# Early tiles handing over to general tiles in a mixture-of-experts kernel: order of fetches, scatters, weight splits and copies

### What does this kernel compute?

```python
def _L0_cond_ref(x, weights, condition):
    W = weights[condition]
    return jnp.einsum('bct,bcd->bdt', x, W)

def _L0_ffn_ref(x, W_gate, b_gate, W_e, b_e):
    logits = x @ W_gate + b_gate
    _, top_idx = jax.lax.top_k(logits, TOP_K)
    y_all = jax.nn.relu(jnp.einsum('bsd,edh->bseh', x, W_e) + b_e)
    y = jnp.take_along_axis(y_all, top_idx[..., None], axis=2)
    return y.mean(axis=2)
x = x + _L0_ffn_ref(_L0_cond_ref(x, L0_cond_weights, itok_B_0_15), ...)
```

### What does the change do?

- GpSimd: the waits for the copies, the stored tiles and the new padding copy, and scatter 0, come before early fetch 6 instead of behind it; scatter 1 behind it; the fetches of tiles 7 and 8 follow one another; then scatters alternate with single fetches as far as scatter 4, and scatters 5 and 6 follow in a row.
- VectorE and ScalarE: the parts of tile 8 are made before the first half of expert 1's weights is split, and the loops start one tile later.
- The copies of x into out (1 MB each) are up to four in flight instead of two; three are issued before the first bias load. The 128 padding rows of out are filled by a copy of x behind them instead of zeros ahead of everything.
- The first stage: the last two weight chunks are split at token tiles 23 and 26 instead of 24 and 28, early tile 0 is transposed at token tile 28 instead of 30 and its low part made at 29, the gate's weight blocks are built at token tile 4 instead of 2, and TensorE waits for them behind token tile 5 instead of 4. The schedule is computed before part(5), and the share of tile 5 is issued later.

```diff
--- before.py
+++ after.py
@@ -202,7 +202,7 @@
         s_yout = [sem(f"s_yout{i}") for i in range(G)]
         s_raw0 = [sem(f"s_raw0{i}") for i in range(RAW)]
         s_raw = [sem(f"s_raw{i}") for i in range(RAW)]
-        s_copy = [sem(f"s_copy{i}") for i in range(2)]
+        s_copy = [sem(f"s_copy{i}") for i in range(G)]
         s_sc = [sem(f"s_sc{i}") for i in range(NG)]
         s_first = [sem(f"s_first{i}") for i in range(EARLY)]
         s_yx = [sem(f"s_yx{i}") for i in range(2)]
@@ -210,7 +210,7 @@
         s_yg = [sem(f"s_yg{i}") for i in range(2)]
         s_cw, s_gw, s_gr, s_gb = sem("s_cw"), sem("s_gw"), sem("s_gr"), sem("s_gb")
         s_fill, s_spare, s_const, s_clr, s_dve = sem("s_fill"), sem("s_spare"), sem("s_const"), sem("s_clr"), sem("s_dve")
-        s_toks = sem("s_toks")
+        s_toks, s_pad = sem("s_toks"), sem("s_pad")
         s_bd0, s_bd, s_y, s_yc, s_turn = sem("s_bd0"), sem("s_bd"), sem("s_y"), sem("s_yc"), sem("s_turn")
         s_wg, s_g, s_LT, s_u = sem("s_wg"), sem("s_g"), sem("s_LT"), sem("s_u")
         s_mask, s_rank, s_rr, s_adr, s_sched = sem("s_mask"), sem("s_rank"), sem("s_rr"), sem("s_adr"), sem("s_sched")
@@ -227,7 +227,7 @@
 
 
 
-        SPLITS = {5: 0, 7: 1, 10: 2, 13: 3, 16: 4, 19: 5, 24: 6, 28: 7}
+        SPLITS = {5: 0, 7: 1, 10: 2, 13: 3, 16: 4, 19: 5, 23: 6, 26: 7}
         GATE = {G * g + 5: g for g in range(NG - 1)}
         GATE2 = {G * g + 6: g for g in range(NG - 1)}
         UNSTACK = {G * g + 7: g for g in range(NG - 1)}
@@ -289,11 +289,11 @@
                     sp.dma_start(raw[:, k % RAW, :], w_rows[bass.ds(e * D + k * P, P), :]).then_inc(s_raw[k % RAW], 16)
 
                 def copy(c):
-                    if c >= 2:
-                        sp.wait_ge(s_copy[c % 2], c // 2 * 16)
+                    if c >= G:
+                        sp.wait_ge(s_copy[c % G], c // G * 16)
                     at = slice(left[c] * P, (left[c] + 2) * P)
                     sp.dma_start(out[at, :].rearrange("(o r) d -> r o d", o=2),
-                                 x_rows[at, :].rearrange("(o r) d -> r o d", o=2)).then_inc(s_copy[c % 2], 16)
+                                 x_rows[at, :].rearrange("(o r) d -> r o d", o=2)).then_inc(s_copy[c % G], 16)
 
                 sp.dma_start(cond, itok).then_inc(s_cw, 16)
                 for i in range(PAIR):
@@ -310,19 +310,19 @@
                         load(n + G)
                     if n in READS:
                         read_first(READS[n])
-                copy(0)
-                copy(1)
+                for c in range(3):
+                    copy(c)
+                read_first(4)
                 sp.wait_ge(s_split, KD)
                 load_bias(0)
-                read_first(4)
-                for c in range(2, 7):
+                for c in range(3, 7):
                     copy(c)
                 read_first(5)
-                for c in range(7, 11):
+                for c in range(7, len(left)):
                     copy(c)
+
+                sp.dma_start(out[TOK:TOK + P, :], x_rows[0:P, :]).then_inc(s_pad, 16)
                 read_first(6)
-                for c in range(11, len(left)):
-                    copy(c)
                 sp.wait_ge(s_alo, EARLY)
                 sp.wait_ge(s_bias, 16)
                 load_bias(1)
@@ -364,7 +364,6 @@
                 pool.sem_inc(s_const, 1)
                 own(nc.gpsimd.memset(zero, 0.0))
                 pool.dma_start(y_dram[0:P, :], zero).then_inc(s_spare, 16)
-                pool.dma_start(out[TOK:TOK + P, :], zero).then_inc(s_spare, 16)
                 pool.dma_start(slots_at, spare).then_inc(s_fill, 16)
 
                 def load_first(k):
@@ -375,7 +374,7 @@
                     if k == 2:
                         pool.wait_ge(s_fill, 16)
                     if k == 3:
-                        pool.wait_ge(s_spare, 32)
+                        pool.wait_ge(s_spare, 16)
                     if k >= RAW:
                         pool.wait_ge(s_split, k - RAW + 1)
                     pool.dma_start(chunk[k % RAW], w_rows[k * P:(k + 1) * P, :]).then_inc(s_raw0[k % RAW], 16)
@@ -465,24 +464,24 @@
                 early(4)
                 early(5)
                 route(7)
-                early(6)
-
-                for j in range(2):
-                    pool.wait_ge(s_copy[j], (len(left) + 1 - j) // 2 * 16)
+                for j in range(G):
+                    pool.wait_ge(s_copy[j], (len(left) + G - 1 - j) // G * 16)
                 for s in range(G):
                     pool.wait_ge(s_xout[s], 16 * (len(STORES) // G))
+                pool.wait_ge(s_pad, 16)
                 scatter_early(0)
+                early(6)
+                scatter_early(1)
                 pool.wait_ge(s_idx, 1)
                 gather(tile(0, EARLY))
-                scatter_early(1)
+                gather(tile(0, EARLY + 1))
                 scatter_early(2)
-                gather(tile(0, EARLY + 1))
+                regather(tile(0, 9))
                 scatter_early(3)
-                regather(tile(0, 9))
+                regather(tile(0, 10))
                 scatter_early(4)
-                regather(tile(0, 10))
+                regather(tile(0, 11))
                 scatter_early(5)
-                regather(tile(0, 11))
                 scatter_early(6)
                 pool.wait_ge(s_idx, 2)
                 scatter(tile(0, 7))
@@ -602,7 +601,7 @@
                     nc.tensor.matmul(psO[0][:, 0:P], ones, before, start=True, stop=True)
                 for n in range(NTILE):
                     product(n)
-                    if n == G:
+                    if n == G + 1:
                         pe.wait_ge(s_wg, 1)
                         pe.wait_ge(s_gb, 16 * Q)
                     if n in GATE2:
@@ -619,8 +618,8 @@
                                          5: lambda: gate(NG - 1, 1), 6: lambda: share(3),
                                          7: lambda: unstack(NG - 1, 4)})
                 early_products(1, hooks={2: lambda: ranks(NG - 1), 5: lambda: share(4)})
-                early_products(2, hooks={2: lambda: share(5)})
-                early_products(3)
+                early_products(2)
+                early_products(3, hooks={0: lambda: share(5)})
                 early_products(4, hooks={0: lambda: share(6)})
                 early_products(5)
                 early_products(6)
@@ -716,7 +715,7 @@
                         split_first(SPLITS[n])
                     if n in GATE2:
                         logits_out(GATE2[n])
-                    if n == NTILE - 2:
+                    if n == NTILE - 4:
                         early_hi(0)
                 early_hi(1)
                 logits_out(NG - 1)
@@ -765,15 +764,16 @@
 
                 act.wait_ge(s_sched, 1)
                 parts(tile(0, EARLY))
+                ahead(EARLY)
                 relu(tile(0, EARLY - 1))
-                ahead(EARLY)
-                with act.Fori(2, SURE // 4, 1) as i:
+                step(2, 0, always)
+                with act.Fori(2, SURE // 4 - 1, 1) as i:
                     for c in range(4):
-                        step(i, c, always)
+                        step(i, c + 1, always)
                 there = guard(act)
-                with act.Fori(SURE // 4, (NT + 4) // 4, 1) as i:
+                with act.Fori(SURE // 4 - 1, (NT + 4) // 4, 1) as i:
                     for c in range(4):
-                        step(i, c, there)
+                        step(i, c + 1, there)
                 split_to(2 * (E - 1))
 
             @block.vector
@@ -967,12 +967,14 @@
                     dve.sem_inc(s_to, 1)
 
                 for n in range(NTILE):
+                    if n == NTILE - 3:
+                        early_lo(0)
                     if n in SPREAD:
                         part(SPREAD[n])
                     if n in UNSTACK:
                         choose(UNSTACK[n])
                     turn_tokens(n)
-                    if n == 2:
+                    if n == G:
                         gate_blocks()
                     if n in SPREAD:
                         read_from(SPREAD[n])
@@ -980,9 +982,8 @@
                         slots(RANKS[n])
                     if n in SPLITS:
                         split_first(SPLITS[n])
-                    if n == NTILE - 2:
+                    if n == NTILE - 4:
                         turn_early(0)
-                        early_lo(0)
                 slots(NG - 2)
                 turn_early(1)
                 early_lo(1)
@@ -996,12 +997,12 @@
                 early_lo(2)
                 read_from(4)
                 finish_early(1)
-                part(5)
                 turn_early(3)
                 early_lo(3)
+                schedule()
+                part(5)
+                finish_early(2)
                 read_from(5)
-                schedule()
-                finish_early(2)
                 first_out(0, EARLY - 1)
                 turn_early(4)
```

(8 more changed lines are left out.)

### Where does the old version spend its time?

One profiled execution on the slowest core, in us unless ns is written; L12 is line 12 of the kernel. 1 busy time (PEld: TensorE's weight loads), 2 busy tenths in 40 slices (PEclk: granted clock), 3 DMA queues, 4 the chain that ended last, 5 costly groups with the idle time before them and its releaser, 6 DMA issues.

```text
span 898.1 us, 16403 instructions
## 1 busy us (share of the span) xinstructions
PE 852.1 (95%) x4102; PEld 676.0 (75%) x4103; DVE 409.9 (46%) x537; ACT 256.2 (29%) x309; POOL 513.3 (57%) x560
## 2 busy tenths in 40 slices
PE   6999799996999999999999999999999999999992
PEld 3444378885878888888888888888888888888882
DVE  3788756426733363335533373335433733333320
ACT  4565412115511151113312241115211511122210
POOL 2167777647576656654675556555655566555310
PEclk9999999997999999999999999999999999999996
DMA  9999999678966586545854485447654655444333
GB/s 322 417 413 395 369 340 316 181 208 230 298 180 122 111 244 159 115 101 122 248 126 99 93 276 121 98 97 207 182 117 93 187 100 117 98 97 97 78 47 47
DMA packets 54472, 163.23 MB, mean 182 GB/s; under 512 B 14378, under 2 KB 14986, under 8 KB 54442
## 3 DMA queue, kind: packets, MB, share of 16 engines
q0 software_dynamic: 26720, 77.79, 39.6%
q1 hardware_dynamic: 21306, 67.65, 21.0%
q10 hardware_dynamic: 6416, 17.44, 4.9%
HBM read 106.47 MB, written 70.94 MB: 198 GB/s over the span
## 4 chain that ended last, share of the span: by engine, by line
PE 80%; DMA 7%; DVE 4%; issue 4%; POOL 3%; ACT 1%; POOLq 0%; ACTq 0%; DVEq 0%; SPq 0%
PE psO L573 76%; PE psO L509 3%; DMA rows<-in_x 2%; POOL rows L416 2%; DMA wgc<-wgc 1%; DMA out<-rows,first_to 1%; DVE turned L814 1%; DMA out<-ys,first_to 1%; PE psG L521 1%; DMA out<-rows,idx_s 1%; POOL out L430 0%; DMA raw<-in_L_cond_weights 0%; DVE w_lo L827 0%; DMA rows<-y_rows,idx_g 0%; POOL idx_g L412 0%
## 5 line engine op out<-in xcount | busy, mean ns | idle before, releaser
L573 PE MATMUL psO<-w_hi,a_hi 128*128 (+1 forms) x1104 | 342.5, 392 | 11.8 <-DVE a_lo L962 9.1
L573 PE MATMUL psO<-w_lo,a_hi 128*128 (+1 forms) x1104 | 341.3, 391 | 0.0
L573 PE MATMUL psO<-w_hi,a_lo 128*128 (+1 forms) x1104 | 341.2, 390 | 0.0
L416 POOL DMA_INDIRECT rows<-y_rows,idx_g x248 | 254.3, 1025 | 108.0 <-issue 53.0
L573 PEld LDWEIGHTS psO<-w_hi,a_hi 128*128 128x128 f32 x1104 | 207.2, 189 | 55.7 <-issue 10.6
L573 PEld LDWEIGHTS psO<-w_hi,a_lo 128*128 128x128 f32 x1104 | 208.2, 189 | 43.4
L573 PEld LDWEIGHTS psO<-w_lo,a_hi 128*128 128x128 f32 x1104 | 208.1, 189 | 43.3
L962 DVE TENSOR_TENSOR a_lo<-ys,a_hi 128x1024 fp32r<-128x1024 f32 x62 | 75.9, 1224 | 112.6 <-ACT a_hi L700 112.6
L688 ACT ACTIVATE ys<-ys 128x1024 f32<-128x1024 f32 x33 | 35.0, 1061 | 262.6 <-DVE ys L924 262.6
L688 ACT ACTIVATE rows<-rows 128x1024 f32<-128x1024 f32 x33 | 35.0, 1061 | 252.4 <-DVE rows L924 252.4
L924 DVE TENSOR_TENSOR rows<-psO,bias 128x1024 f32<-128x1024 f32 x33 | 40.4, 1225 | 128.4 <-PE psO L573 94.8
(11 more groups left out here) (126 smaller groups left out, 330.3 us busy)
## 6 DMA issues: line engine op xcount, KB each, us to landing
raw<-in_L_ffn_W_e SPq DMA_DIRECT2D x56, 512.0 KB, 6.1
rows<-in_x SPq DMA_DIRECT2D x32, 512.0 KB, 9.0
y_rows<-ys ACTq DMA_DIRECT2D x32, 512.0 KB, 8.6
out<-in_x SPq DMA_DIRECT2D x14, 1024.0 KB, 7.6
bias<-in_L_ffn_b_e SPq DMA_DIRECT2D x8, 512.0 KB
rows<-y_rows,idx_g POOLq DMA_INDIRECT x248, 2.9
raw<-in_L_ffn_W_e POOLq DMA_DIRECT2D x4, 512.0 KB, 10.4
bias<-in_L_ffn_W_e POOLq DMA_DIRECT2D x4, 512.0 KB, 8.6
```

Of the source, the lines that this page charges most:

```text
L416: pool.indirect_dma_start(out=rows[:, slot, a * DQ:(a + 1) * DQ], out_offset=None, in_=y_parts, in_offset=bass.IndirectOffsetOnAxis(ap=idx ...
L573: last = nc.tensor.matmul(ps[:, h * BANK:(h + 1) * BANK], a[:, p, k * P:(k + 1) * P], w[:, bass.ds(slot + (k * H + h * BANK), BANK)], star ...
```

### How fast was the old version?

| | before |
|---|---|
| median of 3 runs | 899.33 us (898.58 to 901.3) |
| profiled execution, its own time | 899.77 us |
| its span | 898.1 us |
| TensorE busy | 852.1 us (95%) |
| VectorE, ScalarE, GpSimd busy | 46%, 29%, 57% |
| granted TensorE clock, mean | 0.981 |
| granted TensorE clock, 206 to 230 us | 0.79 |
| TensorE busy, 206 to 230 us | 16.27 of 24.00 us |
| DMA share, 60 to 110, 110 to 160, 230 to 262 us | 1.01, 0.98, 0.89 |

### What was expected?

TensorE is busy 95%, so only idle time can be won: 13.6 us on offer, capped at 6 us by tile 12's fetch behind GpSimd's scatters, less some clock dip: 5 to 6 us, giving 893.8 us, range 887.5 to 898.3.

### What happened to the run time?

Run time stayed within half a per cent, up by 0.40%.

The changed kernel takes 902.63 us (897.96 to 908.41, 28 runs) against 898.65 us (897.10 to 903.08, 28 runs): a ratio of 1.0040, 95% interval 1.0026 to 1.0053. It is slower by 4 us, where 5.5 us faster was forecast. The profiled execution is one of the longer ones, 907.37 us with a span of 905.7 us (before: 899.77 and 898.1), so its differences to before are about twice those of the medians.

What follows compares the result with a forecast made beforehand.

Steps and rivals of the forecast that it cites:

- counter-case: Copies of x four at a time crowd early fetches and scatter landings; chain ends where it was, 899.5 us; same 0.18.
- GpSimd issues back to back up to 172 us: GpSimd has no slack until then, so its chain starts earlier only by moving scatter 0 ahead of early tile 6's fetch.
- Early tile 0's 2.7 us: TensorE's wait at early tile 0: turning that tile two token tiles sooner may recover 2 to 3 us.
- Tile 8's wait of 7.7 us and its clock dip: TensorE waits 7.7 us for tile 8's low part, then loses about 1.8 us at lower clock; the change removes the wait.
- Tile 12 as the new stopper: Tile 12's fetch, behind scatter 7 on GpSimd, makes TensorE wait; tile 12 starts near 255.5 us, capping the gain.
- Moving scatter 0 ahead of the fetch of early tile 6: On GpSimd, starts the scatter chain about 5 us earlier, less the two fetches now in a row before scatter 2.
- the 2 us granted for lighter traffic: In GpSimd's scatter chain up to scatter 7: 2 us more, beside 4 us by the order, as weights load sooner.
- the term of 5 to 6 us: Whole-kernel gain: 6 us off through tile 12's earlier start, with some of a new clock dip against it.

### Why was the prediction wrong?

**What made the kernel slower.** The changed kernel takes 902.63 us against 898.65 us, 4 us more. Two moves of the change did it, both among the seven early tiles. The first, the stronger of the two where each stands alone: the read of early tile 6's row numbers was moved behind the last copies of x on SyncE's queue, and TensorE's early tile 4 cannot start without them. Before, it was issued at 147.4 us and used at 158.2 us with no wait. After, it is issued at 156.7 us, lands 12.5 us later behind copies of 1 MB each, and TensorE stands 5.2 us at the start of early tile 4 and then runs at 1.05 us instead of 0.62 us for a pair of matmuls for some 5 us (granted clock 0.79 from 165 to 172 us, 0.75 from 172 to 180 us); the tile's 48 matmuls take 13.6 us. With this one line moved in the kernel that has only the new order of fetches, scatters and weight splits ("the handover alone"), the time went from 897.6 to 906.9 us. The second cause is VectorE's new order, with the schedule ahead of the row numbers of early tile 5 (and with it the later place of their matmul on TensorE): GpSimd stands 6.9 us ahead of the fetch of early tile 5, where the kernel before issued it without a wait. With the read put back early in the changed kernel the ratio was 1.0027, with the old order as well 0.9981. The four copies in flight are no cause by themselves: they are still in that last kernel, and two in flight with the late read gave 1.0047. The padding copy and the other changes to the first stage are in it too; together they move the ratio from 0.9971 to 0.9981, which the intervals don't tell apart.

**How the two share the loss.** They don't add: both delay the fetch of tile 7. In the changed kernel, taking away the late read alone gave 1.0027 instead of 1.0040, which the intervals don't tell apart (the traces show tile 7's fetch 5.6 us earlier, but that of the changed kernel is of one of its longer executions); taking away the new order alone gave 1.0073, which is slower. Each shows a cost only with the other gone: the new order 0.0046 of the ratio, the late read 0.0092. Tile 7's fetch needs an index table that VectorE makes behind the bias addition of early tile 4, once the slot table has been read. The late read delays the tile (GpSimd then waits 6.5 us ahead of the fetch, for that table), the new order delays the slot table (3.0 us of waiting with the read early), and with neither GpSimd has no wait there. In the traces of all seven kernels that have the new handover and tile 12's fetch where the change has it, the span is the start of tile 7's fetch plus 715.4 to 717.8 us, while that start itself moves from 179.8 us (handover alone) over 188.4 (the changed kernel) to 191.3 (old order, late read). In these traces the delays of the end are delays of that fetch, within 2.4 us.

**The step that failed: only the handover's gain was summed.** The kernel was forecast to be 5 to 6 us faster, as the fetches and scatters in their new order let tile 12 start 6 us sooner. For this the prediction took the seven early tiles as fixed, or better by the 2 to 3 us of early tile 0, and put the copies into its counter-case as crowding. It read the landing times of large copies and never asked what stands behind them on the same queue; the diff showed the read moved from ahead of the last three copies to behind all of them. It also took over from the kernel before that GpSimd issues back to back up to 172 us, and said nothing of VectorE's new order, which puts 6.9 us of waiting into that stretch. So a term of the sum stood at nothing that measured 0.0069 of the ratio, some 6 us (the changed kernel against the handover alone). Its counter-case (ends where it was, 899.5 us) had the right part of the change and neither its way of acting nor its size: the fetch of early tile 6 did come later (173.5 instead of 165.8 us), but that was not what TensorE waited for. One thing of it is in the traces: with the early read and the old order, scatter 0 waits 2.1 us for a copy of x to land.

**Early tile 0's 2.7 us.** The prediction held that turning early tile 0 two token tiles sooner may recover 2 to 3 us. The wait went, and the one at the matmul that spreads the next row numbers grew from 1.6 to 3.9 us (at 109.5 us), as VectorE turned early tile 0 and made its low part ahead of them. The bias addition of early tile 0 stands at 131.57 us in the trace, at 130.72 before: nothing gained.

**Tile 8's wait of 7.7 us and its clock dip.** The prediction let both go with the new order. Right: gone in every kernel with the handover (granted clock from 206 to 230 us 1.00 instead of 0.79 in the changed kernel).

**Tile 12 as the new stopper.** The prediction capped the gain at 5 to 6 us, as tile 12's fetch stands behind scatter 7. Right in kind. With the handover alone tile 12 waits 4.9 us and starts at 257.0 us (255.5 was forecast, 261.5 before), because its fetch stands behind scatter 7. Moving scatter 0 ahead of the fetch of early tile 6 was to bring about 5 us; it came 2.5 us earlier (168.5 instead of 170.9 us), behind 2.2 us of idle time whose end the profile ascribes to nothing. Scatter 2 was put near 190 us and came at 190.9 all the same; scatter 7 was put near 233 and came at 238.1, as scatters 6 and 7, each waiting for the one before to land, followed 8.3 and 11.5 us behind their forerunners (9.7 and 9.3 us before): the 2 us granted for lighter traffic were not there. So the term of 5 to 6 us is 2.7 us in the medians (ratio 0.9971, interval 0.9958 to 0.9984). With the fetches from tile 12 on issued one scatter earlier, tile 12's between scatters 6 and 7 in time that GpSimd spent waiting, the kernel took 891.9 us: the rest of the gain was in that place.

**The clock.** The new idle stretches cost twice, as the old one did. Behind 4.7 to 6.2 us of waiting at tile 12 the last 2736 matmuls took 621.8 to 623.0 us where the kernel before, with 1.4 us of waiting there, had 620.5 (granted clock from 262 to 275 us 0.74 in the changed kernel, from 262 to 300 us 1.00 before). The Trainium skill says, in "TensorE: Matmul & The Clock Gate", section "Part 1: The HAM clock gate", that an idle array falls back to half its clock and gets the full one back only after sustained work; the trace agrees, with pairs of 1.05 and then 0.62 us behind the wait in early tile 4.

**What stays open.** How the loss of 4 us divides between the late read and the new order in a median execution, as their shares depend on one another, and why the old order is worse than the new beside the late read. The executions of the changed kernel lie 10.5 us apart (897.96 to 908.41 us; before 6.0 us), and only a long one was profiled, so no trace shows what a short one does otherwise. The padding copy and the other changes to the first stage were not tried alone.

### What carries over to other kernels?

Issue a small read that a tile hangs on ahead of bulk copies on the same queue (the one moved line cost 9.3 us); when a change moves copies, list what stands behind them in program order and when it is used, and not only how fast they land. In a chain of engines with fixed orders, take away one wait and look for the next place whose deadline comes earlier by the same amount: here that was the fetch of tile 12, and filling GpSimd's wait between two scatters with that fetch gave 5.6 us, twice what the handover itself did. Undo parts of a change one at a time, and in pairs where they meet at one point: one of two delays that meet can look harmless, or even useful, beside the other.

### What did the runs show of the hardware?

A read of 128 numbers of four bytes took 12.5 us from issue to landing behind up to four 1 MB copies and the 0.5 MB padding copy in its queue. In other kernels that have the read behind all copies it took 13.0 and 14.6 us behind as much, 9.7 us behind up to two copies and the padding copy, and 7.4 us behind up to two copies alone. The seven such reads of the changed kernel took 7.0 to 12.5 us, those with the early read 3.5 to 11.1 us. The Trainium skill says in "DMA: Bandwidth & Descriptors", section "Queues, rings and completion order", that each DMA engine takes a queue's descriptors in order. The traces fit that, with the longest landings where most bytes stand ahead, though no run put the read on another queue. For the DMAs that GpSimd issues, the Trainium skill gives, in the section "Anatomy of one DMA — SWDGE (gpsimd) path" of the same page, about 2 us as the fixed part; these reads are on SyncE's queue, and none of them landed in less than 3.5 us in the two kernels named.

Doubling the copies in flight doubled their landing time (7.3 us median with two, 14.8 us with four, in the changed kernel otherwise the same; before 7.6 us) and brought the last of them to issue only 1 us earlier (155.5 instead of 156.5 us). The DMA share from 110 to 160 us was 0.98 before and 1.02 after: with the DMA engines full, more in flight gained nothing that the ratios show (1.0040 with four, 1.0047 with two), and a read behind them took longer to land.
